# A three-layer perceiver kernel on one NeuronCore: a reordered prologue with query halves, row copies waited for by head group, and products of zeros on TensorE

## The chip, the cores and the metric

The kernel runs on one core of a Trainium2 chip. The metric is the device time of one execution in microseconds (us), on that one core. Half a per cent, about 2.2 us here, is what a measurement of this kernel can tell from no change.

## What is computed

Three layers act on `x` (8 batches, 64 rows, 256 columns). The first one is the one that matters here, since it holds most of the time and all of the change:

```python
def _L0_xattn_ref(x, mem, W_kv, W_q, W_proj, b_proj):
    kv = (mem @ W_kv).reshape(B, Nkv, 2, HEADS, HEAD_DIM)      # 16 heads of 16
    k = kv[:, :, 0].transpose(0, 2, 1, 3)
    v = kv[:, :, 1].transpose(0, 2, 1, 3)
    q = (x @ W_q).reshape(B, Nq, HEADS, HEAD_DIM).transpose(0, 2, 1, 3)
    attn = jnp.einsum('bhqd,bhkd->bhqk', q, k) * SCALE
    attn = jax.nn.softmax(attn, axis=-1)
    out = jnp.einsum('bhqk,bhkd->bhqd', attn, v)
    return out.transpose(0, 2, 1, 3).reshape(B, Nq, C) @ W_proj + b_proj
...
x = x + _L0_xattn_ref(_layernorm(x), ctx_1024, ...)    # ctx_1024: 8 batches x 1601 keys x 256
x = x + _L0_attn_ref(_layernorm(x), ...)               # self attention over 64 rows
x = x + _L0_ffn_ref(_layernorm(x), ...)                # top half of the rows by a gate, attention
```

## The kernel before

The cross attention goes batch by batch. Each batch has a **preparation** (its keys and values are projected, and the largest score of each query is found) and an **attention phase** of 26 steps (scores, exponentials, product with the values). The phase of batch b also holds the preparation of batch b+1. Only the preparation of batch 0 has nothing to lie beside: this is the **prologue**, written out by `preparation()` as one list of steps which all engines walk in the same order. Each engine does its part of a step and waits on semaphores. The steps of the prologue are:

- **G(mh)**: TensorE projects half of the queries (fp32, two matmuls of 128x512, which the trace records as four) into one PSUM bank; ScalarE writes their high part `q_hi` (two activations), VectorE their low part `q_lo` (two operations). 24 DMAs then copy 32-row pieces of both into `q_stack_all`, three for each of eight **head groups** g (two heads each).
- **K(mh, c, ahead)**: six matmuls project 128 key columns (half mh of the heads) for chunk c of four chunks of 401 or 400 keys, into one of two PSUM buffers `pj`; ScalarE copies the high part to `k_hi`, and **D(K...)** is VectorE's low part `k_lo`, which frees the buffer. "ahead" means chunks of the next batch. The six matmuls need the rounding rest `ctx_lo` of the context, and `w_kv_lo` of the weights.
- After the four chunks of a half mh, SyncE's queue issues 12 DMAs (three for each head group) that copy 32-row pieces of `k_hi` and `k_lo` into `k_stack`.
- **W(v)** and **V(v)**: three matmuls each, together the values of one tile of 128 keys; ScalarE and VectorE (**D(V, v)**) take them out as for K.
- **Q**: ScalarE copies the batch's queries from `q_stack_all` to `q_stack`.
- **A(u)**: unit u of 32 (head group u // 4, key chunk u % 4): one matmul of 401 columns into one of two PSUM banks (`max_banks`), of which VectorE takes the maximum (`unit_max`). The bank of u is free for u+2 after that.
- **M** joins the maxima (VectorE, three small operations), and **T** brings them into the query operand (8 small matmuls, one ScalarE copy). Then the first scores of batch 0 can be computed.

In the kernel before, both G steps stand first, then eight K chunks, six value tiles, and the query copy Q for all head groups. Then come the 32 units, with the remaining seven value tiles and four K chunks of batch 1 spread between them. Unit 0 waits for all 24 query copies and for all twelve copies of the keys' first half:

```python
if u == 0:
    pe.wait_ge(qcur_ready, n + 1)
if u % (UNITS // 2) == 0:
    pe.wait_ge(ks_ready[2 * u // UNITS], 16 * KD * (n + 1))
```

Half of the query copies (head groups 0 to 3) are issued by SyncE's queue ahead of the key copies, the other half by GpSimd. The loads go out on SyncE's queue in the order x, constants, w_kv, context of batch 0, context of batch 1. The second and third layer (the tail, after 350 us) are untouched.

Of the kernel before, what the change touches and what calls it, by code (L numbers as in the profile page):

```python
# [9 lines left out]
AHEAD = 4  # L10
# [9 lines left out]
V_FIRST = 6  # L20
# [54 lines left out]
def preparation():  # L75


    chunks = [(mh, c) for mh in range(2) for c in range(4)]
    steps, late = [("G", 0), ("G", 1)], []
    for s in [("K",) + c + (False,) for c in chunks] + [("V", v) for v in range(V_FIRST)]:  # L80
        steps += ([("W", s[1])] if s[0] == "V" else []) + [s] + late
        late = [("D",) + s]
    steps += late + [("Q",)]

    more = [m for v in range(V_FIRST, 13) for m in (("W", v), ("V", v), ("D", "V", v))]
    more += [m for c in chunks[:AHEAD] for m in (("K",) + c + (True,), ("D", "K") + c + (True,))]
# [30 lines left out]
def perceiver_layer(nc, x, ctxT, w_kv, w_q, w_proj, vecs, w_attn, w_ffn, consts, ms_rows, out):  # L117
# [27 lines left out]
    with ctx:  # L145
# [32 lines left out]
        ident16 = sb("ident16", [128, 128], f16)  # L178
        x_sb = sb("x_rows", [128, NT, D])
# [184 lines left out]
        def query_rows(eng, g, done):  # L364

            eng.wait_ge(ql_ready, 2 * (g // 4) + 2)
            part = slice(32 * (g % 4), 32 * (g % 4) + 32)
            for row, src in ((0, q_hi), (32, q_hi), (64, q_lo)):
                eng.dma_start(Qall[row:row + 32, g, :, :], src[part, g // 4, :, :]).then_inc(done, 16)
# [4 lines left out]
        def _(sp):  # L374
            sp.dma_start(x_sb[:, :, :], x.rearrange("(t p) d -> p t d", p=128)).then_inc(ld_x, 16)
            sp.dma_start(CN[:, :], consts).then_inc(ld_const, 16)
            sp.dma_start(wkv32[:, :, :], w_kv.rearrange("(c p) n -> p c n", p=128)).then_inc(ld_wkv, 16)
            sp.dma_start(ctx32[0][:, :, :], ctxT[0].rearrange("c p k -> p c k")).then_inc(ctx_ld[0], 16)
            sp.dma_start(ctx32[1][:, :, :], ctxT[1].rearrange("c p k -> p c k")).then_inc(ctx_ld[1], 16)

            def key_operand(b, n, nb, mh):
# [3 lines left out]
                for g in range(4):  # L385
                    part = slice(32 * g, 32 * g + 32)
                    for row, src in ((0, Kh), (32, Kl), (64, Kh)):
                        sp.dma_start(Ks[nb][row:row + 32, 4 * mh + g, :],
                                     src[part, mh, :]).then_inc(ks_ready[mh], 16)
# [34 lines left out]
        def _(pool):  # L424
            for i in range(2):
                pool.memset(Vs[i][:, :, :, 32:33], WS).then_inc(fills, 1)
            pool.memset(epsc[:, :], EPS).then_inc(fills, 1)
# [739 lines left out]
```

## Time and profile before

| | us |
|---|---|
| median of 3 runs (431.37 to 433.55) | 432.54 |
| the profiled execution | 432.43 |
| its span, first to last instruction | 430.5 |
| prologue: start to the first scores of batch 0 | 61.63 |
| of it: start to unit 0 | 36.59 |
| of it: unit 0 to the maxima's joining (M) | 22.68 |
| of it: M, T and the operand copy | 2.36 |

The mean TensorE clock granted over the span is 0.948 of full speed. Engines are called PE (TensorE), DVE (VectorE), ACT (ScalarE), POOL (GpSimd) and SP (SyncE) in the profile; "q" behind a name is its instruction queue, where DMAs are issued. The duration of a matmul record runs on into the next one's, so that a rate is read from one start to the next.

### The profile page before, as it was taken

To read this page: it belongs to the slowest core of one execution; us is meant where nothing else is said; L and a number is where in the kernel's file an instruction comes from. 1 tells how busy PE (TensorE), PEld (TensorE's weight loads), DVE (VectorE), ACT (ScalarE), POOL (GpSimd) and SP (SyncE) were. 2 spreads that over 40 slices of the span, in tenths; PEclk is the share of its full clock that TensorE was granted. 3 is DMA by queue.
4 is the path that set the end of the run, shared out by engine and by line. 5 is a ranking of instruction groups with operands and counts; after the bars stand their busy time and mean duration, and the time that the engine had idled before them with its cause. 6 is when DMAs were issued, how large, how long until landed. Compare 5 with 4: busy or idle time off the path is not lost.

```text
span 430.5 us, 10716 instructions
## 1 busy us (share of the span) xinstructions
PE 374.2 (87%) x4360; PEld 268.7 (62%) x4360; DVE 340.2 (79%) x737; ACT 228.0 (53%) x469; POOL 204.9 (48%) x193
## 2 busy tenths in 40 slices
PE   1896879999999999999999999999997977874977
PEld 1343336776867677677667767776776754563855
DVE  3545967997998799799889988997897857958453
ACT  2442247557656755765676577557656841130440
POOL 2590215873693488169547816960474624202000
PEclk9996999999999999999999999999998879988597
DMA  8476955125604640660445056203600000000001
GB/s 307 165 195 154 332 198 137 39 77 161 144 7 155 139 93 12 201 153 23 154 110 121 2 179 150 59 3 87 145 3 2 2 2 0 2 0 1 2 2 50
DMA packets 15161, 40.51 MB, mean 94 GB/s; under 512 B 3780, under 2 KB 5444, under 8 KB 15108
## 3 DMA queue, kind: packets, MB, share of 16 engines
q1 hardware_dynamic: 14456, 38.78, 32.0%
q0 software_dynamic: 384, 0.79, 0.8%
q8 instruction: 34, 0.56, 0.5%
q10 hardware_dynamic: 272, 0.26, 0.2%
q14 instruction: 15, 0.12, 0.1%
HBM read 18.04 MB, written 0.52 MB: 43 GB/s over the span
## 4 chain that ended last, share of the span: by engine, by line
DVE 47%; PE 41%; ACT 5%; issue 4%; DMA 1%; POOL 1%; DVEq 0%; POOLq 0%
DVE unit_max L834 26%; PE pj L1096 16%; DVE probs_lo L361 5%; DVE v_stack L828 5%; PE bank L1035 3%; PE acc_banks L1057 3%; PE max_banks L1110 3%; DVE k_lo L823 2%; PE pj L891 2%; PE max_banks L891 2%; PE bank L891 2%; DVE neg_max_hilo L841 2%; ACT probs L585 2%; PE acc_banks L891 1%; PE bank L1067 1%
## 5 line engine op out<-in xcount | busy, mean ns | idle before, releaser
L361 POOL TENSOR_TENSOR probs_lo<-probs 128x512 f16<-128x512 f32 x120 | 133.0, 1113 | 115.9 <-ACT probs L585 113.6
L585 ACT ACTIVATE probs<-bank 128x512 f32<-128x512 f32 (+1 forms) x208 | 123.3, 596 | 63.9 <-PE bank L1035 62.9
L834 DVE TENSOR_REDUCE unit_max<-max_banks 128x1 f32<-128x401 f32 x256 | 133.7, 566 | 9.0 <-PE max_banks L1110 8.7
L1110 PE MATMUL max_banks<-k_stack,q_stack 96*128 96x401 f16 x256 | 87.4, 345 | 11.2 <-DVE unit_max L834 7.1
L361 DVE TENSOR_TENSOR probs_lo<-probs 128x512 f16<-128x512 f32 (+1 forms) x88 | 72.7, 835 | 15.5 <-ACT probs L585 15.4
L1035 PE MATMUL bank<-q_stack,k_stack 98*128 98x128 f16 (+1 forms) x832 | 82.2, 222 | 1.4 <-ACT q_stack L627 1.1
L1057 PE MATMUL acc_banks<-v_stack,probs 128*128 128x65 f16 (+1 forms) x832 | 73.4, 193 | 3.4 <-DVE probs_lo L361 1.9
L1060 PE MATMUL acc_banks<-v_stack,probs_lo 128*128 128x33 f16 (+1 forms) x832 | 70.3, 179 | 0.0
L1035 PEld LDWEIGHTS bank<-q_stack,k_stack 98*128 98x128 f16 (+1 forms) x832 | 60.2, 100 | 14.3 <-ACT q_stack L627 1.3
L1057 PEld LDWEIGHTS acc_banks<-v_stack,probs 128*128 128x128 bf16 (+1 forms) x832 | 61.8, 98 | 8.8 <-DVE probs_lo L361 2.9
L1096 PE MATMUL pj<-w_kv_hi,ctx 128*128 128x256 f16 (+1 forms) x208 | 58.1, 279 | 5.6 <-DVE k_lo L823 5.0
L1060 PEld LDWEIGHTS acc_banks<-v_stack,probs_lo 128*128 128x128 f16 (+1 forms) x832 | 55.1, 97 | 9.9
L1096 PE MATMUL pj<-w_kv_hi,ctx_lo 128*128 128x256 f16 (+1 forms) x208 | 57.3, 275 | 0.0
L1096 PE MATMUL pj<-w_kv_lo,ctx 128*128 128x256 f16 (+1 forms) x208 | 57.2, 275 | 0.0
L612 ACT ACTIVATE v_stack<-pj 128x256 f16<-128x256 f32 (+1 forms) x104 | 40.4, 389 | 30.3 <-PE pj L1096 29.8
L823 DVE TENSOR_TENSOR k_lo<-pj,k_hi 128x401 f16<-128x401 f32 (+1 forms) x64 | 36.5, 571 | 15.0 <-ACT k_hi L602 14.9
L828 DVE TENSOR_TENSOR v_stack<-pj,v_stack 128x256 f16<-128x256 f32 (+1 forms) x104 | 43.1, 414 | 3.9 <-ACT v_stack L612 3.3
L602 ACT ACTIVATE k_hi<-pj 128x401 f16<-128x401 f32 (+1 forms) x64 | 32.3, 504 | 25.2 <-PE pj L1096 25.2
L1096 PE MATMUL pj<-ctx,w_kv_hi 128*128 128x400 bf16 (+1 forms) x128 | 43.8, 342 | 2.0 <-DVE k_lo L823 1.5
L1110 PEld LDWEIGHTS max_banks<-k_stack,q_stack 96*128 96x128 f16 x256 | 24.6, 96 | 30.5 <-DVE unit_max L834 19.4
L1096 PE MATMUL pj<-ctx,w_kv_lo 128*128 128x400 bf16 (+1 forms) x128 | 43.5, 340 | 0.0
L1096 PE MATMUL pj<-ctx_lo,w_kv_hi 128*128 128x400 f16 (+1 forms) x128 | 42.4, 331 | 0.0
(208 smaller groups left out, 431.2 us busy)
## 6 DMA issues: line engine op xcount, KB each, us to landing
ctx<-ctxT SPq DMA_DIRECT2D x8, 1601.0 KB, 6.8
k_stack<-k_hi SPq DMA_DIRECT2D x128, 100.1 KB, 2.2
k_stack<-k_lo SPq DMA_DIRECT2D x64, 100.1 KB, 2.2
w_attn_sb<-w_attn SPq DMA_DIRECT2D x1, 1024.0 KB, 7.7
w_ffn_sb<-w_ffn SPq DMA_DIRECT2D x1, 1024.0 KB, 10.1
vectors<-vecs SPq DMA_DIRECT2D x1, 896.0 KB, 5.5
q_stack_all<-k_stack SPq DMA_DIRECT2D x12, 64.0 KB, 3.0
q_stack_all<-k_stack POOLq DMA_DIRECT2D x12, 64.0 KB, 2.8
```

Source lines behind the costliest of these rows:

```text
L361: eng.tensor_tensor(out=Plo[0:kn, g, :], in0=P32[0:kn, g, :], in1=P32[0:kn, g, :].bitcast(bf16)[:, 1::2], op=ALU.subtract).then_inc(done, 1)
L585: act.activation(P32[0:kn, g, :], bank[i % 2][0:kn, :], ACT.Exp, bias=EXP_SHIFT, scale=EXP_SCALE).then_inc(exp_done, 1)
L602: act.activation(Kh[:, mh, EDGE[c]:EDGE[c + 1]], pj[:, 0:EDGE[c + 1] - EDGE[c]], ACT.Copy)\
L612: act.activation(Vs[nb][0:kn, kt, :, 0:32], pj[0:kn, 0:D].rearrange("p (g n) -> p g n", g=HP), ACT.Copy)\
L823: dve.tensor_tensor(out=Kl[:, mh, cols], in0=pj[:, 0:EDGE[c + 1] - EDGE[c]], in1=Kh[:, mh, cols], op=ALU.subtract).then_inc(pj_free, 1)
L828: dve.tensor_tensor(out=V[0:kn, kt, :, 33:65], in0=pj[0:kn, 0:D].rearrange("p (g n) -> p g n", g=HP), in1=V[0:kn, kt, :, 0:32], op=ALU.sub ...
L834: dve.tensor_reduce(m2[:, u // 4, u % 4:u % 4 + 1], ab2[:, u % 2, 0:UW], AX.X, ALU.max)\
L1035: last = pe.matmul(bank[i % 2][0:kn, 128 * q:128 * q + 128], Ks[j][0:98, g, 128 * kt:128 * kt + kn], Qcur[j][0:98, g, :, :].rearrange("p h ...
L1057: pe.matmul(o, P32[0:kn, r, 128 * q:128 * q + 128].bitcast(bf16)[:, 1::2], Vs[j][0:kn, kt, g, :], start=(kt == 0 and q == 0), stop=False, ...
L1060: last = pe.matmul(o[:, 0:33], Plo[0:kn, r, 128 * q:128 * q + 128], Vs[j][0:kn, kt, g, 0:33], start=False, stop=(kt == KT - 1), skip_group ...
L1096: last = pe.matmul(o, l, r, start=(k == 0 and s[0] != "V"), stop=(k == len(todo) - 1 and s[0] != "W"))
L1110: pe.matmul(ab2[:, u % 2, 0:UW], Qcur[nb][0:96, g, :, :].rearrange("p h q -> p (h q)"), Ks[nb][0:96, g, a:a + UW], start=True, stop=True). ...
```

## The change

The prologue's list is rewritten. Only half of the queries (G 0) stands ahead of the keys, and the other half lies between the third and the fourth K chunk; VectorE's part of G is a step of its own, L. Two value tiles instead of six stand ahead of unit 0; the other eleven lie whole (W and V together) between the units. `("Z", n)` is new: n products of a tile of zeros, 128x512 f16, written to the second of the two maximum banks. 26 of them stand at the very start of TensorE's program, 9 behind the transposes of x, 6 ahead of unit 0.

```diff
-    steps, late = [("G", 0), ("G", 1)], []
-    for s in [("K",) + c + (False,) for c in chunks] + [("V", v) for v in range(V_FIRST)]:
-        steps += ([("W", s[1])] if s[0] == "V" else []) + [s] + late
-        late = [("D",) + s]
-    steps += late + [("Q",)]
...
+    steps = [("Z", 9), ("G", 0), K[0], K[1], ("D",) + K[0], ("L", 0), K[2], ("D",) + K[1], ("G", 1), K[3], ("D",) + K[2],
+             ("D",) + K[3], K[4], ("L", 1), K[5], ("D",) + K[4], K[6], ("D",) + K[5], K[7], ("D",) + K[6],
+             ("W", 0), ("V", 0), ("D",) + K[7], ("W", 1), ("V", 1), ("D", "V", 0), ("Z", 6)]
+    more = [[("W", v), ("V", v)] for v in range(2, 13)] + [[k] for k in ahead]
+    late = [("D", "V", 1)]
     for u in range(32):
+        if u % 8 == 0:
+            steps.append(("Q", u // 8))
         steps.append(("A", u))
-        steps += more[len(more) * u // 32:len(more) * (u + 1) // 32]
-    return steps + [("M",), ("T",)]
+        for task in more[len(more) * u // 32:len(more) * (u + 1) // 32]:
+            steps += late + task
+            late = [("D",) + task[-1]]
+    return steps + late + [("M",), ("T",)]
```

The waits in front of the units go by head group, the query copy Q by pairs of groups:

```diff
-                    if u == 0:
-                        pe.wait_ge(qcur_ready, n + 1)
-                    if u % (UNITS // 2) == 0:
-
-                        pe.wait_ge(ks_ready[2 * u // UNITS], 16 * KD * (n + 1))
+                    if n == 0:
+                        if u % 8 == 0:
+                            pe.wait_ge(qcur_ready, u // 8 + 1)
+                        if u % 4 == 0:
+                            pe.wait_ge(ks_first[g], 48)
```

The loads and their rests: w_kv goes ahead of the constants; the context of batch 0 is loaded in two halves. Its rest `ctx_lo` is made by chunks, chunks 0 to 2 on VectorE and chunk 3 on GpSimd (before, one half of the columns' depth each, whole rows); the weights' high and low parts are made in two halves, keys first.

```diff
-            sp.dma_start(ctx32[0][:, :, :], ctxT[0].rearrange("c p k -> p c k")).then_inc(ctx_ld[0], 16)
+            for half in range(2):
+                cols = slice(EDGE[2 * half], EDGE[2 * half + 2])
+                sp.dma_start(ctx32[0][:, :, cols], ctxT[0].rearrange("c p k -> p c k")[:, :, cols])\
+                    .then_inc(ctx_first[half], 16)
```

All 24 query copies are issued by GpSimd, and SyncE's queue issues no query copies:

```diff
-            for g in range(G_SP):
-                query_rows(sp, g, q_sp)
             phase(-1, 0, 0, False)
...
-            for g in range(G_SP, HP):
-                query_rows(pool, g, q_pool)
+            for g in range(HP):
+                pool.wait_ge(ql_ready, 2 * (g // 4) + 2)
+                part = slice(32 * (g % 4), 32 * (g % 4) + 32)
+                for row, src in ((0, q_hi), (32, q_hi), (64, q_lo)):
+                    pool.dma_start(Qall[row:row + 32, g, :, :], src[part, g // 4, :, :]).then_inc(q_rows[g // 2], 16)
```

What the new order puts where is seen best on two engines. First TensorE at the start of its program. Before, from its first matmul on (L874 are the transposes of x, L1067 is G, L1096 with 401 columns the first K chunk):

```order
L874 MATMUL acc_banks<-consts_sb,k_stack 128x128 [waits xn_ready,ld_const]
L874 MATMUL acc_banks<-consts_sb,k_stack 128x128 [waits xn_ready] x7
L1067 MATMUL bank<-k_stack 128x512 [waits ld_wq,xnT_ready]
L1067 MATMUL bank<-k_stack 128x512 x3
L1096 MATMUL pj<-ctx,w_kv_hi 128x401 [waits pj_free,wl_ready,clo_ready]
```

And now (L895 are the products of zeros, L904 the transposes, L1098 is G, L1134 the K chunk):

```order
L895 MATMUL max_banks<-zeros 128x512 [waits zeros_ready]
L895 MATMUL max_banks<-zeros 128x512 x25
L904 MATMUL acc_banks<-consts_sb,k_stack 128x128 [waits xn_ready,ld_const]
L904 MATMUL acc_banks<-consts_sb,k_stack 128x128 [waits xn_ready] x7
L895 MATMUL max_banks<-zeros 128x512 x9
L1098 MATMUL bank<-k_stack 128x512 [waits ld_wq,xnT_ready]
L1098 MATMUL bank<-k_stack 128x512
L1134 MATMUL pj<-ctx,w_kv_hi 128x401 [waits pj_free,clo_dve,wl_ready]
```

26 and 9 products of zeros stand around the transposes, and two of G's four matmuls are gone from ahead of the first K chunk. Second, VectorE at the end of the prologue, before (L828 is D of a value tile, L834 the maximum of a unit, L823 D of a K chunk, L839 the first operation of M):

```order
L828 TENSOR_TENSOR v_stack<-pj,v_stack 65x8x32 [waits hi_done]
L834 TENSOR_REDUCE unit_max<-max_banks 128x1 [waits a_ready] x2
L823 TENSOR_TENSOR k_lo<-pj,k_hi 128x401 [waits hi_done]
L834 TENSOR_REDUCE unit_max<-max_banks 128x1 [waits a_ready] x2
L823 TENSOR_TENSOR k_lo<-pj,k_hi 128x400 [waits hi_done]
L834 TENSOR_REDUCE unit_max<-max_banks 128x1 [waits a_ready] x2
L823 TENSOR_TENSOR k_lo<-pj,k_hi 128x400 [waits hi_done]
L834 TENSOR_REDUCE unit_max<-max_banks 128x1 [waits a_ready] x2
L823 TENSOR_TENSOR k_lo<-pj,k_hi 128x400 [waits hi_done]
L839 TENSOR_REDUCE neg_max<-unit_max 128x8 [waits a_free]
```

And now, in the same order of names (L851, L857, L846, L862):

```order
L851 TENSOR_TENSOR v_stack<-pj,v_stack 65x8x32 [waits hi_done]
L857 TENSOR_REDUCE unit_max<-max_banks 128x1 [waits a_ready] x2
L846 TENSOR_TENSOR k_lo<-pj,k_hi 128x401 [waits hi_done]
L857 TENSOR_REDUCE unit_max<-max_banks 128x1 [waits a_ready] x2
L846 TENSOR_TENSOR k_lo<-pj,k_hi 128x400 [waits hi_done]
L857 TENSOR_REDUCE unit_max<-max_banks 128x1 [waits a_ready] x2
L846 TENSOR_TENSOR k_lo<-pj,k_hi 128x400 [waits hi_done] x2
L862 TENSOR_REDUCE neg_max<-unit_max 128x8 [waits a_free]
```

The last K chunk of batch 1 now stands behind the last unit, so that two `k_lo` operations follow the last maximum instead of one.

## Rows read from the trace of the kernel before

**Rows 1.** The page: TensorE's granted clock, in tenths, in 40 slices of 10.76 us.

```profile
PEclk9996999999999999999999999999998879988597
```

**Rows 2.** Stretches of the prologue: start:end, length; busy PE, PEld, DVE, ACT, POOL; clock.

```profile
28.07:36.59 8.52, 4.77 (x37) 3.08 (x38) 3.12 (x7) 3.68 (x8) 4.22 (x2) 0.97 0.66 157
36.59:59.27 22.68, 19.60 (x98) 9.74 (x98) 20.48 (x43) 4.77 (x11) 4.73 (x6) 0.86 0.80 270
59.27:61.63 2.36, 0.61 (x8) 0.42 (x8) 0.53 (x4) 1.02 (x1) 0.00 (x0) 1.00 0.38 86
```

**Rows 3.** The chain that ended last, 8 to 30 us: start, length, what.

```profile
9.12 2.22 PE acc_banks L874 x8
...
11.37 0.60 ACT k_stack L507
...
12.02 5.46 PE bank L1067 x8
...
17.51 1.27 ACT k_stack L592 x2
...
18.81 1.41 DVE k_stack L813 x2
...
20.76 1.24 PE pj L1096 x6
...
22.02 0.52 ACT k_hi L602
...
22.56 0.59 DVE k_lo L823
```

**Rows 4.** TensorE in order of time (weight loads first, then matmuls).

```profile
14.74 0.34 PEld L1067 LDWEIGHTS bank<-k_stack 128*128 128x128 f32 x1 [0.52 <-issue]
15.59 0.19 PEld L1067 LDWEIGHTS bank<-k_stack 128*128 128x128 f32 x1 [0.51 <-issue]
...
36.59 0.83 PE L1110 MATMUL max_banks<-k_stack,q_stack 96*128 96x401 f16 x2 [3.08 <-issue]
...
42.75 0.34 PE L1096 MATMUL pj<-w_kv_hi,ctx 128*128 128x256 f16 x1
...
52.22 0.34 PE L1096 MATMUL pj<-ctx,w_kv_hi 128*128 128x401 bf16 x1
52.40 0.34 PE L1096 MATMUL pj<-ctx,w_kv_lo 128*128 128x401 bf16 x1
```

**Rows 5.** Who issues the row copies, SP's and GpSimd's queues in order of time.

```profile
18.52 7.75 SPq L369 DMA_DIRECT2D q_stack_all<-k_stack  x12
26.32 0.79 SPq L388 DMA_DIRECT2D k_stack<-k_hi  x1
...
33.70 0.59 SPq L388 DMA_DIRECT2D k_stack<-k_lo  x1
...
20.52 6.08 POOL L369 DMA_DIRECT2D q_stack_all<-k_stack  x12 [4.43 <-DVE k_stack L813]
```

**Rows 6.** The page: DMA issues, KB each, median us from issue to landing.

```profile
k_stack<-k_hi SPq DMA_DIRECT2D x128, 100.1 KB, 2.2
...
q_stack_all<-k_stack POOLq DMA_DIRECT2D x12, 64.0 KB, 2.8
```

**Rows 7.** The chain that ended last, 28 to 62 us.

```profile
37.41 0.64 PE pj L1096 x3
...
48.33 0.33 DVE v_stack L828
48.66 1.50 DVE unit_max L834 x3
...
54.22 0.49 DVE k_lo L823
```

**Rows 8.** Groups of like instructions, 9 to 62 us: busy, mean ns, idle before.

```profile
L834 DVE TENSOR_REDUCE unit_max<-max_banks 128x1 f32<-128x401 f32 x32 | 17.2, 569 | 4.4 <-PE max_banks L1110 4.4
...
L665 DVE TENSOR_TENSOR ctx_lo<-ctx 128x1601 f16<-128x1601 f32 x1 | 1.8, 1831 | 0.5 <-DMA ctx<-ctxT 0.5
```

More of the change, by code:

```diff
@@ L178, in perceiver_layer @@
         ident16 = sb("ident16", [128, 128], f16)
+        zeros = sb("zeros", [128, 512], f16)
         x_sb = sb("x_rows", [128, NT, D])
@@ L362, in probs_rest, with first_ctx_lo @@
                               in1=P32[0:kn, g, :].bitcast(bf16)[:, 1::2], op=ALU.subtract).then_inc(done, 1)
[L364 to L369, printed above, removed]
+        FIRST_LO = {clo_dve: (0, 1, 2), clo_pool: (3,)}
+        def first_ctx_lo(eng, chunk, done):
+            cols = slice(EDGE[chunk], EDGE[chunk + 1])
+            eng.wait_ge(ctx_first[chunk // 2], 16)
+            for c in range(2):
+                eng.tensor_tensor(out=ctx_lo[0][:, c, cols], in0=ctx32[0][:, c, cols],
+                                  in1=ctx32[0][:, c, :].bitcast(bf16)[:, 2 * cols.start + 1:2 * cols.stop:2],
+                                  op=ALU.subtract).then_inc(done, 1)
         block = ctx.enter_context(nc.Block())
@@ L388, in key_operand @@
                         sp.dma_start(Ks[nb][row:row + 32, 4 * mh + g, :],
-                                     src[part, mh, :]).then_inc(ks_ready[mh], 16)
+                                     src[part, mh, :]).then_inc(ks_first[4 * mh + g] if b == -1 else ks_ready[mh], 16)
             def phase(b, n, nb, load):
@@ L503, in _ @@
             act.wait_ge(ld_wkv, 16)
-            act.activation(Wkv[:, :, :], wkv32[:, :, :], ACT.Copy, scale=WS).then_inc(wh_ready, 1)
+            for m in range(2):
+                cols = slice(D * m, D * m + D)
+                act.activation(Wkv[:, :, cols], wkv32[:, :, cols], ACT.Copy, scale=WS).then_inc(wh_ready, 1)
             for c in range(2):
@@ L596, in step @@
                     p, pj = pj_of(s, n, nb)
-                    if (mh, c) == (0, 0) and not (isinstance(n, int) and n == 0):
-                        for half_of_heads in range(2):
-                            act.wait_ge(ks_ready[half_of_heads], 16 * KD * n)
+                    if c == 0 and n == 1:
+                        for g in range(4):
+                            act.wait_ge(ks_first[4 * mh + g], 48)
+                    if c == 0 and n > 1:
+                        act.wait_ge(ks_ready[mh], 16 * KD * (n - 1))
                     act.wait_ge(pj_ready, p + 1)
@@ L660, in _, with first_w_lo @@
                                   ALU.subtract, ALU.mult).then_inc(xn_ready, 1)
[L661 to L666 removed]
+            def first_w_lo(m):
+                cols = slice(D * m, D * m + D)
+                dve.wait_ge(wh_ready, m + 1)
+                dve.scalar_tensor_tensor(out=Wkv_lo[:, :, cols], in0=wkv32[:, :, cols], scalar=WS, in1=Wkv[:, :, cols],
+                                         op0=ALU.mult, op1=ALU.subtract).then_inc(wl_ready, 1)
+            first_w_lo(0)
+            for chunk in FIRST_LO[clo_dve]:
+                first_ctx_lo(dve, chunk, clo_dve)
+            first_w_lo(1)
             chain = [0]
@@ L868, in _, with idle_products @@
             pe.sem_inc(pv_done, 4)
+            def idle_products(count):
+                for _ in range(count):
+                    pe.matmul(ab2[:, 1, :], zeros[:, 0:128], zeros[:, :], start=True, stop=True)
+            pe.wait_ge(zeros_ready, 1)
+            idle_products(26)
             pe.wait_ge(ld_const, 16)
```

64 lines of the change are left out of this document (37 added, 27 removed).

## The prediction

> **What bounds the kernel now.** I read the granted clock first. It is full from slice 5 on until the tail, and one slice of the early part stands out: the fourth (from 32.3 to 43.0 us) has a 6 [rows 1]. The windows over the prologue say the same: 0.97 in the stretch that ends with the first unit, and 0.86 over the units [rows 2]. The change touches nothing behind the first scores of batch 0 but a few waits that had long been satisfied, so the question is only when those first scores start: at 61.63 us now. The prologue has three stages.
>
> *From the start to unit 0, 36.59 us.* The chain that ended last [rows 3] shows the reader a single thread. The transposes of x start at 9.12 as soon as the first normalised rows are there, and take 2.22 us; ScalarE copies (0.60), and then both halves of G take 5.46 us on TensorE, at half clock until 15.59, where the weight loads drop from 0.34 to 0.19 us [rows 3, 4]. ScalarE (1.27) and VectorE (1.41) take out the second G before VectorE can free the first `pj` buffer. From 20.76 on K chunks go in pairs, each pair as long as TensorE 1.24, ScalarE 0.52, VectorE 0.59 and the two steps between: 23.20 - 20.76 = 2.44 us for two, by the same pattern [rows 3]. But VectorE and TensorE are through with what stands ahead of unit 0 long before 36.59: in the stretch from 28.07 to 36.59 TensorE is busy 4.77 of 8.52 us [rows 2]. Unit 0 is preceded by 3.08 us in which TensorE had nothing [rows 4]. What it waits for is in SyncE's queue: twelve query copies take 18.52 to 26.3, only then go the key copies out, the twelfth at 33.70 + 0.59 = 34.3, and one takes 2.2 us to land: 36.5 [rows 5, 6]. So the transfers set unit 0, and the queue's issuing time of about 0.6 us each is what makes them late.
>
> *Unit 0 to M, 22.68 us.* VectorE is busy 20.48 of it [rows 2], and it is the bound: a maximum takes 0.50 us from start to start (1.50 for three), D of a value tile 0.33, D of a K chunk 0.49 [rows 7]. That makes 32 x 0.50 + 7 x 0.33 + 4 x 0.49 = 20.3. The other 2.4 are waits of VectorE. The whole group of maxima idled 4.4 us for TensorE, of which some 2.7 is the wait for unit 0 itself [rows 8]. The rest lies where TensorE still runs at half clock, until 42.75, after its idle time [rows 4], and beside the K chunks.
>
> *M, T and the copy, 2.36 us* [rows 2]. Not changed.
>
> **The change, step by step.** I lay out the new order with the durations above.
>
> *Products of zeros, 26.* GpSimd fills the tile behind two other fills. I take 2.2 us for it being ready, from its first instruction at 0.7 and three fills of about half a microsecond each (estimate). At half clock 3 matmuls of 256 columns take 0.64 us, so 512 columns take 0.43; at full clock 401 columns take 52.40 - 52.22 = 0.18, so 512 take 0.23 [rows 7, 4]. When does the clock rise? The trace has two rises: 15.59, which is 6.5 us after TensorE's first work at 9.12 (3.6 after G's start at 12.02), and 42.75, which is 6.2 us after 36.59 [rows 3, 4]. For the end of the 26 that gives: rise 6.3 us on, at 8.5, 14.7 done and 11.3 x 0.23 = 2.6 left, so 11.1; rise 3.6 us on, at 5.8, 8.4 done and 17.6 x 0.23 = 4.0 left, so 9.8. The transposes could start at 9.12. So the zeros cost them 0.7 to 2.0 us; I take 1.3, a start at 10.4. At full clock they take half of 2.22, 1.1, so 11.5, about where they ended before (11.34).
>
> The Trainium skill (TensorE: Matmul & The Clock Gate, Part 1: The HAM clock gate) gives start to start N ÷ 1.2 GHz on the cold array and N ÷ 2.4 GHz plus 2.5 ns on the warm one, 427 and 216 ns for 512 columns. By that page the 26 would end 0.2 us earlier than by the rows; the two rates of the trace agree within 6%.
>
> *Nine more* take 2.0 us, to 13.5, and cover ScalarE's two copies (the second ends at about 12.2). G 0 could start at 12.2 without them, so they cost 1.3 us on the path. G 0 is half of G at full clock: 2 of 4 matmuls, 4 records at 0.43 (from 5.46 = 4 x 0.855 + 4 x 0.43, with the rise in the middle, plus the first's start-up) = 1.7 us, to 15.2. So **K 0 starts at 15.2, instead of 17.3**. The data is there: VectorE is through with the normalised rows at about 9.9, half the weights' rest takes 0.6, and chunk rests of 401 elements at 1831/1601 ns each take 2 x 0.46 + start-up, 1.0 a chunk [rows 8], so chunk 0 is ready at 11.6, chunk 2 at 13.6. The later constants (w_kv now goes ahead of them) still land before 9.
>
> *Eight K chunks.* TensorE 15.2; ready 16.4; ScalarE first finishes G 0 (1.27, from 15.3 to 16.6), then K 0 to 17.1; D at 17.75; L 0 (1.41) to 19.2; D K1 19.7. TensorE does K 2 at 17.8, G 1 18.9 to 20.6, K 3 20.6 to 21.8; ScalarE is with G 1 until 22.0, K 3 22.5, D K3 at **23.1** (before: 24.2). L 1 to 24.5, D K4 25.05, K 6 from 25.1, D K6 27.45; K 7 from 26.2, D K7 28.5 (before: 29.1). V 0 27.5; V 1 needs D K7: 28.55 to 29.2. Six products of zeros at 0.23 are 1.3 us, to **30.5**. ScalarE's copy of a quarter of the queries lies beside them.
>
> *The transfers.* SyncE's queue has no query copies, so its first key copy goes out at 23.1, not 26.3. A head group is three issues, 2.0 us: group 0 is out at 25.2 and lands at 27.4, the second at 29.4, and so on; the last of all eight at about 41.3 with the pace of before (12 issues in the 8.0 us from 26.3 to 34.3). Unit 4g needs group g, and a group of units takes about 2.8 us, so the last is needed at 50. GpSimd issues 24 query copies at 6.08/12 = 0.51, twelve from 19.2 and twelve from 25.3 to 31.4, landing 2.8 later [rows 5, 6]; the first pair is there at 25.1, the last at 34.2 and needed by unit 24, at 47. None is on the path. So **unit 0 starts at 30.5 instead of 36.59**: 6.1 us gained.
>
> *The units.* VectorE's sum grows, since eleven value tiles and not seven stand there, and D V1: 32 x 0.50 + 12 x 0.33 + 4 x 0.49 = 21.9. The clock stays full: TensorE's longest gap ahead of it is about a microsecond, where it kept its clock before. So no half-clock waits: A(u+1) behind a whole value tile is ready 0.05 + 0.18 + 0.66 + 0.35 = 1.24 after the maximum of u-2, and VectorE then has 0.50 + 0.50 + 0.33 = 1.33 to do. Behind a K chunk it is ready at 1.64 against 1.49: I take 0.2 for each of three, 0.6. The last K chunk stands behind unit 31: ready 1.46 after the maximum of 29, ScalarE and VectorE 1.1, so M starts at +2.6 where VectorE's own work would end at +2.0: 0.6. From the first maximum at 30.85 that gives 21.9 + 1.2, so **M at 54.0 instead of 59.27**.
>
> *Elsewhere.* GpSimd's rest of batch 1's context moves to 31.4 to 37.1 and is first used at about unit 25. The tail's weights are issued 3 us earlier. The extra fill and the unused semaphores cost nothing. The tail's clock of 0.5 to 0.9 stands at other times; I take it as it is, with 1 us both ways.
>
> *Sum*, on the profiled execution: 432.43 - (59.27 - 54.0) = 432.43 - 5.3 = **427.1 us**. It ran 0.1 below the median of 432.54, so the same by the median: 427.2.
>
> **The rivals.**
>
> *The gain is smaller, 2.5 to 4 us.* The row copies by head group would not help if what is needed for group 0 comes with everything else of its half, as now: 23.1 + 12 x 0.65 + 2.2 = 33.1 instead of 30.5. Then the clock, idle since 29.2 apart from the zeros, is in question too. It costs 2.6 us: 429.8. The same size comes from a slow rise (0.6 later) with VectorE waiting 0.5 us at each K chunk and 0.1 at each of eleven value tiles (2.0). For it: GpSimd has a queue of 24 copies of which only twelve have been seen in a row, and SyncE's first key copy took 0.79 us to issue and not 0.59 [rows 5]. Against it: 3 us of slack on group 0, 5 us on the first pair. 429 to 430.5.
>
> *More gain, 7 us or more.* The clock rises early and the zeros end before the rows are there: K 0 at 14.2. And the units run at VectorE's bare sum. 427.1 - 1.0 - 0.8 = 425.3.
>
> *No change.* The clock rises late both times: the products of zeros end at 11.1 and the units begin at half clock nonetheless, because the K stage has gaps. VectorE's sum is 1.6 us longer anyway. 427.1 + 0.7 for the zeros + 1.3 for VectorE's waits at half clock (half of the 2.4 above) + 2.6 for the copies = 431.7.
>
> *Slower: products of zeros do not raise the clock.* Zeros make no signal change, and the trace shows only rises behind real data. Then 26 take 11.2 us at half clock, to 13.4; the transposes 2.2, to 15.6; nine more 3.9, to 19.5; G 0 3.4, to 22.9. K 0 starts 7.7 us later than in my sum, and M at 61.7: 434.9. It decides as soon as TensorE's early train is more than 5.3 us longer than I have it. For it: no row has a product of zeros. Against: nothing in the rows ties the rise to values. The Trainium skill (the same page, Part 1) describes the gate as watching how busy the array is, and lists zeroed inputs as running unthrottled under another limiter; by it this rival falls away.
>
> **How the numbers follow.** Forecast (gain of 4 to 7 us): 0.70. More: 0.07. Smaller gain: 0.13. No change: 0.05. Slower: 0.05. Half a per cent is 2.2 us, about what a measurement of this kernel can tell from no change: 0.90 faster by more, 0.05 within, 0.05 slower. Range: down to 425.0 (the case of more gain), up to 430.0 (into the smaller gain); 0.15 is left out above and a little below. It also takes in the bounds of the zeros' cost (0.7 to 2.0) and of the tail's clock.
>
> **What would show it.** In the changed profile: clock full in every slice of the prologue; transposes at 10.4 and ended by 11.5; G 0 at 13.5; K 0 at 15.2; first key copy on SyncE's queue at 23.1; unit 0 at 30.5, preceded by products of zeros and not by idle time; VectorE busy 22 of some 23.2 us from there; M at 54.0, behind two `k_lo`; first scores 2.36 later, at 56.4; every phase as long as before. It would be wrong if zeros do not raise the clock, if G 0 waits for the zeros longer than 2 us, or if VectorE waits for row copies between the units.

## The result, and the profile after

| | us | ratio to before |
|---|---|---|
| before, 9 runs | 432.85 (431.37 to 434.94) | |
| changed, 9 runs | 429.56 (428.39 to 430.65) | 0.9924, 95% interval 0.9902 to 0.9946 |
| predicted | 427.2 (425.0 to 430.0) | |

The change is 3.3 us faster, in the stated range, where 5.3 was forecast. (Ratios below leave out as slow a run that is over 1.5% above the fastest of its kernel, which concerns two of the six with early query copies, 430.45 and 430.55.) The profiled execution took 429.88, its span is 428.1: 2.4 us less than before's. Where the time came from and where it went is read from the same events in both traces. T is the set of eight small matmuls which bring a batch's maxima into its query operand.

| event | before | predicted | after | gain so far |
|---|---|---|---|---|
| K 0 on TensorE | 17.3 | 15.2 | 14.97 | 2.3 |
| first key copy issued | 26.32 | 23.1 | 22.87 | 3.5 |
| unit 0 | 36.59 | 30.5 | 30.14 | 6.5 |
| M starts | 59.27 | 54.0 | 54.15 | 5.1 |
| first scores of batch 0 | 61.63 | 56.4 | 57.69 | 3.9 |
| T of batch 1 | 96.55 | - | 94.67 | 1.9 |
| T of batch 2 | 135.24 | - | 133.36 | 1.9 |
| last operation of the last phase starts | 351.14 | - | 349.59 | 1.6 |

Up to M the forecast is met within 0.4 us at each event. Then 3.2 us go: 1.2 between M and the first scores, 2.0 in phase 0. Behind it only 0.3 more goes until the tail, which gives back 0.9.

TensorE in order of time, changed kernel (columns as in [rows 4]): the products of zeros, the transposes, nine more, G 0, K 0, six more, units 0 and 1, T, the first scores.

```profile
2.24 8.35 PE L895 MATMUL max_banks<-zeros 128*128 128x512 f16 x26 [2.24 <-POOL zeros L439]
10.43 1.04 PE L904 MATMUL acc_banks<-consts_sb,k_stack 128*128 128x128 f32 x8
11.31 2.10 PE L895 MATMUL max_banks<-zeros 128*128 128x512 f16 x9
13.25 1.88 PE L1098 MATMUL bank<-k_stack 128*128 128x512 f32 x4
14.97 0.34 PE L1134 MATMUL pj<-ctx,w_kv_hi 128*128 128x401 bf16 x1
...
28.84 1.46 PE L895 MATMUL max_banks<-zeros 128*128 128x512 f16 x6
30.14 0.51 PE L1152 MATMUL max_banks<-k_stack,q_stack 96*128 96x401 f16 x2
...
55.57 1.01 PE L1159 MATMUL max_banks<-ident,neg_max_hilo 128*2 128x128 f16 x8 [2.49 <-DVE neg_max_hilo L866]
57.69 0.61 PE L1063 MATMUL bank<-q_stack,k_stack 98*128 98x128 f16 x4 [1.11 <-ACT q_stack L646]
```

The zeros raise the clock: 26 take 8.35 us, which is less than the 11.2 at half clock, and the transposes behind them take 1.04 where they took 2.22 [rows 3]. Unit 0 starts right behind products of zeros, with no idle time, where it had 3.08 us of it [rows 4]. The last two rows show the loss. TensorE sat idle for 2.49 us ahead of T (before, 1.66), T took 1.01 instead of 0.61, and the first scores 0.61 instead of 0.40: half clock. The page's row of the granted clock has its low slice (a 6) not over the first units any more (32.3 to 43.0 us) but over M, T and the first scores (53.5 to 64.2 us; compare [rows 1]):

```profile
PEclk9999969999999999999999999999998878997686
```

The busy time by windows says how far it reaches. The columns are the stretch, its length, the busy time and number of operations of PE, PEld, DVE, ACT and POOL, the granted clock, the share of the DMA engines and GB/s:

```profile
54.15:57.69 3.54, 1.01 (x9) 0.73 (x9) 1.29 (x4) 1.02 (x1) 1.34 (x2) 0.66 0.95 311
57.69:62.00 4.31, 4.31 (x19) 2.44 (x20) 1.73 (x3) 1.59 (x3) 0.00 (x0) 0.50 0.76 176
62.00:94.67 32.67, 30.81 (x405) 23.01 (x404) 29.48 (x60) 20.36 (x42) 23.75 (x20) 1.00 0.26 65
```

Windows of the kernel before: the same stretch of phase 0 had twice the matmuls at full clock.

```profile
61.63:66.00 4.37, 4.37 (x36) 2.84 (x37) 2.44 (x4) 3.19 (x6) 0.53 (x1) 1.00 0.57 130
```

19 matmuls in 4.31 us against 36 in 4.37, with TensorE busy throughout both: that is the 2.0 us of phase 0. Why the idle time ahead of T is longer is seen on VectorE and GpSimd, in order of time, changed kernel:

```profile
53.66 0.58 DVE L846 TENSOR_TENSOR k_lo<-pj,k_hi 128x400 f16<-128x400 f32 x1 [0.31 <-ACT k_hi L620]
54.15 0.18 DVE L862 TENSOR_REDUCE neg_max<-unit_max 128x8 f32<-128x32 f32 x1
54.36 0.47 DVE L864 TENSOR_SCALAR neg_max_hilo<-neg_max 128x8 f16<-128x8 f32 x1
54.87 0.65 DVE L866 SCALAR_TENSOR_TENSOR neg_max_hilo<-neg_max,neg_max_hilo 128x8 f16<-128x8 f32 x1
```

```profile
53.54 1.27 POOL L495 TENSOR_TENSOR w_attn_sb<-w_attn_sb,vectors 128x512 f32<-128x512 f32 x1 [3.14 <-DMA w_ffn_sb<-w_ffn]
54.76 0.73 POOL L497 TENSOR_TENSOR vectors<-vectors 128x256 f32<-128x256 f32 x1
```

M's first operation took as long as before (0.18). Its second and third took 0.47 and 0.65 us where they took 0.17 each before, and each ends when one of GpSimd's two operations on the tail's weights does (54.81, 55.49). Before, GpSimd was through with those two at 56.6, and M started at 59.27. M was moved 5.1 us earlier and the weights, whose loads are the queue's next work, only 1.1: they now meet. The Trainium skill (SBUF — State Buffer, section SBUF: two separate sides) describes a port pair that GpSimd shares with some operations of VectorE, those with two inputs in SBUF among them, as an exclusive lock held for a whole instruction; the rows of the second and third operation agree with it.

### The profile page after: what moved, and what is told of

Its sections match the earlier page's. It is cut to its first block, busy times and chain, and to the rows that moved or that the text cites. A ratio compares the mean times of both kernels' runs of the same rounds, so it can differ in the third digit from the quotient of the medians.

```text
span 428.1 us, 10828 instructions
## 1 busy us (share of the span) xinstructions
PE 380.7 (89%) x4401; PEld 271.5 (63%) x4401; DVE 341.4 (80%) x743; ACT 228.1 (53%) x473; POOL 210.6 (49%) x207
## 4 chain that ended last, share of the span: by engine, by line
PE 45%; DVE 45%; ACT 5%; issue 4%; POOL 1%; DVEq 0%; POOLq 0%
DVE unit_max L857 24%; PE pj L1134 18%; DVE probs_lo L368 5%; DVE v_stack L851 4%; PE bank L1063 4%; PE max_banks L1152 3%; PE acc_banks L1085 3%; PE max_banks L895 3%; DVE k_lo L846 2%; PE pj L919 2%; PE max_banks L919 2%; DVE neg_max_hilo L864 2%; ACT probs L602 2%; PE bank L919 1%; ACT k_hi L620 1%
## 5 line engine op out<-in xcount | busy, mean ns | idle before, releaser
L857 DVE TENSOR_REDUCE unit_max<-max_banks 128x1 f32<-128x401 f32 x256 | 133.5, 566 | 7.1 <-PE max_banks L1152 6.9
L1152 PE MATMUL max_banks<-k_stack,q_stack 96*128 96x401 f16 x256 | 85.2, 338 | 8.4 <-DVE unit_max L857 6.2
L1134 PE MATMUL pj<-w_kv_hi,ctx 128*128 128x256 f16 (+1 forms) x208 | 57.3, 276 | 5.2 <-DVE k_lo L846 5.0
L1134 PE MATMUL pj<-w_kv_hi,ctx_lo 128*128 128x256 f16 (+1 forms) x208 | 56.5, 272 | 0.0
L1134 PE MATMUL pj<-w_kv_lo,ctx 128*128 128x256 f16 (+1 forms) x208 | 56.4, 271 | 0.0
L846 DVE TENSOR_TENSOR k_lo<-pj,k_hi 128x401 f16<-128x401 f32 (+1 forms) x64 | 36.6, 571 | 19.3 <-ACT k_hi L620 18.2
L620 ACT ACTIVATE k_hi<-pj 128x401 f16<-128x401 f32 (+1 forms) x64 | 32.3, 505 | 26.2 <-PE pj L1134 26.2
L1134 PE MATMUL pj<-ctx,w_kv_hi 128*128 128x400 bf16 (+1 forms) x128 | 44.6, 349 | 1.7 <-DVE k_lo L846 1.2
L851 DVE TENSOR_TENSOR v_stack<-pj,v_stack 128x256 f16<-128x256 f32 (+1 forms) x104 | 43.1, 414 | 1.5 <-ACT v_stack L630 0.9
L1134 PE MATMUL pj<-ctx,w_kv_lo 128*128 128x400 bf16 (+1 forms) x128 | 44.2, 345 | 0.0
L1134 PE MATMUL pj<-ctx_lo,w_kv_hi 128*128 128x400 f16 (+1 forms) x128 | 43.0, 336 | 0.0
L1152 PEld LDWEIGHTS max_banks<-k_stack,q_stack 96*128 96x128 f16 x256 | 24.5, 96 | 26.3 <-DVE unit_max L857 16.1
```

Of the source, the lines that this page charges most:

```text
L620: act.activation(Kh[:, mh, EDGE[c]:EDGE[c + 1]], pj[:, 0:EDGE[c + 1] - EDGE[c]], ACT.Copy)\
L846: dve.tensor_tensor(out=Kl[:, mh, cols], in0=pj[:, 0:EDGE[c + 1] - EDGE[c]], in1=Kh[:, mh, cols], op=ALU.subtract).then_inc(pj_free, 1)
L851: dve.tensor_tensor(out=V[0:kn, kt, :, 33:65], in0=pj[0:kn, 0:D].rearrange("p (g n) -> p g n", g=HP), in1=V[0:kn, kt, :, 0:32], op=ALU.sub ...
L857: dve.tensor_reduce(m2[:, u // 4, u % 4:u % 4 + 1], ab2[:, u % 2, 0:UW], AX.X, ALU.max)\
L1134: last = pe.matmul(o, l, r, start=(k == 0 and s[0] != "V"), stop=(k == len(todo) - 1 and s[0] != "W"))
L1152: pe.matmul(ab2[:, u % 2, 0:UW], Qcur[nb][0:96, g, :, :].rearrange("p h q -> p (h q)"), Ks[nb][0:96, g, a:a + UW], start=True, stop=True). ...
```

## The experiments

"T of batch 1" is the measure of the trace; it holds all of the prologue and phase 0 and nothing of the tail.

| kernel | median | ratio to before, interval | unit 0 | M | first scores | T of batch 1 |
|---|---|---|---|---|---|---|
| changed | 429.56 | 0.9924 (0.9902 to 0.9946) | 30.14 | 54.15 | 57.69 | 94.67 |
| zeros before T | 428.06 | 0.9906 (0.9880 to 0.9932) | 29.7 | 53.72 | 56.46 | 91.38 |
| GpSimd later | 428.48 | 0.9910 (0.9877 to 0.9943) | 30.0 | 54.02 | 56.38 | 91.31 |
| both | 427.25 | 0.9874 (0.9849 to 0.9898) | 29.9 | 53.87 | 56.61 | 91.54 |
| early query copies (ratio from four of six runs) | 426.89 | 0.9843 (0.9804 to 0.9882) | 29.7 | 52.44 | 54.80 | 90.45 |
| no zeros | 430.99 | 0.9943 (0.9921 to 0.9966) | 31.03 | 55.06 | 58.46 | 95.73 |
| few zeros | 428.66 | 0.9898 (0.9866 to 0.9930) | 30.40 | 54.43 | 57.12 | 94.39 |
| key waits by half | 434.75 | 1.0030 (1.0007 to 1.0053) | 35.60 | 61.04 | 63.40 | 99.87 |
| before, GpSimd copies | 433.76 | 1.0012 (0.9988 to 1.0036) | 36.87 | 59.10 | 61.46 | 98.73 |
| before, zeros | 433.98 | 1.0009 (0.9983 to 1.0034) | 36.51 | 57.81 | 60.17 | 96.44 |
| before, zeros twice | 432.60 | 0.9980 (0.9951 to 1.0009) | 38.14 | 59.44 | 61.80 | 96.73 |
| three edits | 426.04 | 0.9831 (0.9797 to 0.9865) | 29.8 | 52.53 | 55.27 | 90.20 |
| three edits, denser | 425.88 | 0.9837 (0.9804 to 0.9869) | 29.52 | 51.76 | 54.11 | 90.21 |

**What falls in the wait for T.** Zeros before T:

```diff
-    return steps + late + [("M",), ("T",)]
+    return steps + late + [("M",), ("Z", 10, "ring"), ("T",)]     # into a free bank
```

> The changed kernel, with ten more products of zeros on TensorE between the last K chunk and T, written to a free bank. Theory A (the clock falls in the 2.5 us in which TensorE waits for M, and phase 0 pays for it): the clock is full from 53 to 62 us, T takes 0.6 instead of 1.0 us, the first scores start about 0.4 earlier (57.3), and the eight small matmuls of T of batch 1 come 2.4 us earlier than the 94.67 of the changed kernel, at 92.3; time about 427.2. Rival B (phase 0 is longer because of transfers or GpSimd's work that now falls beside it): T of batch 1 stays within 0.5 of 94.3 and the time within 0.5 of the changed kernel's.

TensorE, in order of time:

```profile
52.49 2.32 PE L895 MATMUL bank<-zeros 128*128 128x512 f16 x10
54.74 0.61 PE L1159 MATMUL max_banks<-ident,neg_max_hilo 128*2 128x128 f16 x8
56.46 0.40 PE L1063 MATMUL bank<-q_stack,k_stack 98*128 98x128 f16 x4 [1.11 <-ACT q_stack L646]
```

T is at full clock and T of batch 1 comes 3.3 us earlier; 0.4 of that was there at unit 0, and 0.4 is a collision with GpSimd that was milder in this execution. Of the rest, 0.4 is T and 2.1 is phase 0. Theory A holds, rival B falls: nothing was taken out of phase 0, and it is 34.92 us from the first scores to T of batch 1, as in the kernel before (96.55 - 61.63). Five of the six runs are from 427.69 to 428.27 us with a mean granted clock of 0.956; the sixth is at 430.50 with 0.948, and without a trace of it, it stays open where it lost its clock.

GpSimd's weights work held back:

```diff
             pool.wait_ge(ld_tw, 48)
+            pool.wait_ge(m_rows, 1)
```

> The changed kernel, with GpSimd's two operations on the tail's weights held back until T's copy is done. If they slow VectorE's last two operations of M (0.49 and 0.66 us instead of 0.18 each), M is 0.8 us shorter and TensorE's wait before T 1.7 instead of 2.5 us; then the clock may be kept too, as it was in the kernel before with 1.66 us, and the gain is 0.8 + 0.4 + 2.0 = 3.2 us (426.4). If only the collision goes and the clock still falls: 0.8 us. If GpSimd is not the cause of the long M: nothing.

VectorE, in order of time:

```profile
54.02 0.17 DVE L863 TENSOR_REDUCE neg_max<-unit_max 128x8 f32<-128x32 f32 x1
54.23 0.17 DVE L865 TENSOR_SCALAR neg_max_hilo<-neg_max 128x8 f16<-128x8 f32 x1
54.44 0.17 DVE L867 SCALAR_TENSOR_TENSOR neg_max_hilo<-neg_max,neg_max_hilo 128x8 f16<-128x8 f32 x1
```

TensorE, same stretch:

```profile
54.67 0.61 PE L1160 MATMUL max_banks<-ident,neg_max_hilo 128*2 128x128 f16 x8 [1.71 <-DVE neg_max_hilo L867]
```

M is short, the wait 1.71, the clock kept, T of batch 1 3.4 us earlier. So the collision alone made the wait long enough in these two traces. Over all runs it is less clear-cut. A run's mean granted clock comes in steps of 0.004. The seven runs of this kernel were at 0.956 (426.85, 427.06, 427.19 us), 0.952 (428.48, 428.92) and 0.948 (430.41, 430.68): one step is about 1.7 us here. The nine runs of the changed kernel were all at 0.948 or 0.952. My reading is that with a wait of 1.7 us the clock is kept in some executions and not in others; the traces further down show both after 1.66 us, but for these seven runs it is argued and not shown, since the mean holds the tail too. Both edits together:

> Both: ten products of zeros before T, and GpSimd's weights work held back. If the two causes add: first scores at 56.5, T of batch 1 at 91.5, time 426.4. If holding back GpSimd alone already keeps the clock, this one is no faster than that one, or up to 0.5 slower for the ten products, which last 2.2 us against a wait of 1.7.

All six runs are at 0.956, from 425.97 to 427.80, and the interval (0.9849 to 0.9898) lies below the changed kernel's (0.9902 to 0.9946). So the collision, the wait before T and the half clock after it cost the change some 2 us, which the two edits together take back. What each gives alone is shown by the traces only: the intervals of both single edits reach into the changed kernel's. The trace of the pair is 0.2 us behind the single edit, as expected for ten products that last longer than M.

**The units.** Query copies three units earlier:

```diff
-        if u % 8 == 0:
-            steps.append(("Q", u // 8))
+        if u in (0, 5, 13, 21):
+            steps.append(("Q", (u + 3) // 8))
```

> The changed kernel, with the second to fourth query copy of ScalarE three units earlier (before units 5, 13 and 21 instead of 8, 16 and 24). My reading: in ScalarE's order each copy stands behind the high part of a value tile, which TensorE makes just before the unit that needs the copy, so VectorE waits 0.27, 0.27 and 0.76 us. Then units 0 to M take 22.7 us instead of 24.0, and the time falls by 1.3 us. Rival: the copies wait for their rows from the transfers; then the waits stay or grow.

In the changed kernel, TensorE's rows ahead of units 8, 16 and 24:

```profile
35.40 0.34 PE L1152 MATMUL max_banks<-k_stack,q_stack 96*128 96x401 f16 x1 [0.60 <-ACT q_stack L641]
...
40.95 0.52 PE L1152 MATMUL max_banks<-k_stack,q_stack 96*128 96x401 f16 x2 [0.60 <-ACT q_stack L641]
...
46.99 0.52 PE L1152 MATMUL max_banks<-k_stack,q_stack 96*128 96x401 f16 x2 [0.78 <-ACT q_stack L641]
```

These waits are gone, and 22.7 us from unit 0 to M is met. Over all runs the ratio of the medians is 0.9874, against 0.9901 for the zeros before T and 0.9911 for GpSimd later; it looks like the largest single step, but so few runs do not separate the three. M (52.44 to 53.0) is now over before GpSimd's weights are there, so it meets no collision either, and its profile has the full clock. Its runs spread most, from 424.03 at 0.960 to 430.55 at 0.948. That this is because nothing holds the clock before T is likely, but no trace of a late run shows it.

**What the products of zeros are worth.** None at all:

```diff
-            idle_products(26)
...
-    steps = [("Z", 9), ("G", 0), ...   ("D", "V", 0), ("Z", 6)]
+    steps = [("G", 0), ...   ("D", "V", 0)]
```

> The changed kernel without any product of zeros (26, 9 and 6 gone). My reading: the zeros buy the transposes and G 0 the full clock but stand ahead of them for as long. Without them the transposes run from 9.1 to 11.3 as before the change, G 0 from 12.0 to 15.5 at half clock, K 0 starts at 15.5 instead of 15.0, unit 0 at about 30.2 instead of 30.1: the time is within 1 us of the changed kernel's. Rival (the zeros carry the gain): K 0 at 17 or later, or the K stage at half clock, and at least 2 us slower than the changed kernel.

```profile
9.45 2.21 PE L903 MATMUL acc_banks<-consts_sb,k_stack 128*128 128x128 f32 x8 [9.45 <-DVE k_stack L678]
12.34 3.78 PE L1097 MATMUL bank<-k_stack 128*128 128x512 f32 x4 [0.69 <-ACT k_stack L524]
```

G 0 ran to 16.1 at half clock, K 0 came 0.9 us later than with the zeros (15.91) and unit 0 0.9 later. The ratio is 0.2% behind the changed kernel's, and the intervals overlap: the zeros are worth about 1 us, not the change's gain. With 18 and no others:

> The changed kernel with 18 products of zeros at the start instead of 26, none behind the transposes and none ahead of unit 0. If the zeros cost what I put them at (1.3 us ahead of the transposes, 1.3 behind them): transposes at 9.3 to 10.5, G 0 at 11.9, K 0 at 13.6, unit 0 at about 28.8 and M about 1.4 us earlier than in the changed kernel, at 52.7; that is ahead of GpSimd's weights work, so M is short, the clock is kept and the time falls to about 426. Rival: with the wait between transposes and G 0 the clock falls, or VectorE's rests of the context set K 0, and unit 0 stays at 30.

```profile
2.24 5.40 PE L895 MATMUL max_banks<-zeros 128*128 128x512 f16 x18 [2.24 <-POOL zeros L439]
9.96 1.64 PE L904 MATMUL acc_banks<-consts_sb,k_stack 128*128 128x128 f32 x8 [2.32 <-DVE k_stack L678]
12.34 3.40 PE L1098 MATMUL bank<-k_stack 128*128 128x512 f32 x4 [0.74 <-ACT k_stack L524]
```

The first rival came true: 18 end at 7.6, the rows come at 9.96 in this execution, and behind 2.32 us of idle time G 0 is at half clock (3.40 instead of 1.88). Unit 0 came 0.3 us later and not 1.3 earlier. The 1.3 us that I put down as the cost of the nine products buys the clock of G 0, 1.5 us. The profiled execution was the slowest of six (430.89); the median, 428.66, is 0.9 under the changed kernel's with overlapping intervals, so 26, 9 and 6 products are not shown to be worth more than 18 and none.

**The transfers.** Key waits by half again, the rest of the change kept:

```diff
-                        if u % 4 == 0:
-                            pe.wait_ge(ks_first[g], 48)
+                        if u % 16 == 0:
+                            for group in range(g, g + 4):
+                                pe.wait_ge(ks_first[group], 48)
```

> The changed kernel with the key copies waited for by halves again (units 0 and 16 wait for four head groups each), the rest unchanged. The twelfth key copy goes out at about 31 and lands at about 33.3 instead of group 0's third at 27.5: unit 0 at 33.3 instead of 30.1, and TensorE is idle for 3 us ahead of it, so its clock falls as it did in the kernel before. About 3 us for the wait, 1 for the clock; the fall before T is there already: time 432 to 433. If the waits by head group are worth nothing, the time is unchanged.

TensorE at unit 0, and in the next block three issues in SyncE's queue:

```profile
35.60 0.83 PE L1153 MATMUL max_banks<-k_stack,q_stack 96*128 96x401 f16 x2 [5.79 <-DMA k_stack<-k_hi]
```

```profile
22.37 0.60 SPq L402 DMA_DIRECT2D k_stack<-k_hi  x1
...
31.11 1.63 SPq L402 DMA_DIRECT2D k_stack<-k_lo  x1
32.79 1.23 SPq L402 DMA_DIRECT2D k_stack<-k_hi  x2
```

Unit 0 is 5.5 us later than in the changed kernel, not 3.2, and the time is above before's (434.75 against 433.61 in the same series): without this wait nothing of the gain is left. The step is larger than expected because the issues are slower. The twelfth goes out at 32.79, 10.4 us after the first. In the kernel before, this is the twelfth, 8.0 us after the first at 26.32 [rows 5]:

```profile
34.33 1.23 SPq L388 DMA_DIRECT2D k_stack<-k_hi  x2
```

The other side of it, the kernel before with `G_SP = 0`:

> The kernel before, with all 24 query copies issued by GpSimd and none by SyncE's queue. By my chain the first key copy then goes out when the fourth k_lo is done, at 24.2 instead of 26.3, the twelfth at 32.2, and unit 0 starts at 34.4 instead of 36.6. TensorE's wait before it is about 1 us instead of 3.1, so its clock stays full: 1.3 us more. M at about 55.8, time 3 to 3.5 us under before. If TensorE's order and not the transfers set unit 0, it stays at 36.6.

SyncE's queue, and in the next block ScalarE's copy of the queries and TensorE at unit 0:

```profile
24.61 0.59 SPq L388 DMA_DIRECT2D k_stack<-k_hi  x1
...
28.05 2.61 SPq L388 DMA_DIRECT2D k_stack<-k_hi  x2
...
33.71 2.11 SPq L388 DMA_DIRECT2D k_stack<-k_hi  x2
```

```profile
34.20 1.04 ACT L620 ACTIVATE q_stack<-q_stack_all 96x1024 f16<-96x1024 f16 x1
...
36.87 0.83 PE L1108 MATMUL max_banks<-k_stack,q_stack 96*128 96x401 f16 x2 [2.99 <-issue]
```

The first key copy goes out 1.7 us earlier, and unit 0 starts no earlier. That was the outcome named for TensorE's order, but TensorE was idle for 2.99 us ahead of unit 0 and ScalarE's copy had ended at 35.24, so it still waits for transfers: the twelfth key copy goes out at 33.71, only 0.6 us earlier than before, and unit 0 starts 3.2 us behind it, where it was 2.3. GpSimd issues 24 query copies from 18.9 to 30.9 here. From 18 to 36 us some of SyncE's issues take 0.6 us and others 1.3 to 2, and a key copy's median landing is 3.2 us where it was 2.3 in the same stretch. That GpSimd's issues are the cause is not shown: the two from 33.71, 2.11 us, are slow though GpSimd had issued its last, and the kernel before has two in 1.97 us at 31.68. To move copies to another queue gave nothing by itself.

**The clock in the kernel before.** 14 products of zeros in its wait for unit 0:

```diff
-    steps += late + [("Q",)]
+    steps += late + [("Q",), ("Z", 14)]
```

> The kernel before, with 14 products of zeros on TensorE in its 3.1 us wait for unit 0 and nothing else. The clock then stays full from 33 us on, unit 0 stays at 36.6, and the units from 36.6 to M take 1.3 us less than 22.7 (VectorE's waits at half clock). Time about 431.1 on before's 432.4. If products of zeros did not count for the clock, nothing changes.

```profile
33.24 3.19 PE L1106 MATMUL max_banks<-zeros 128*128 128x512 f16 x14
36.51 0.50 PE L1117 MATMUL max_banks<-k_stack,q_stack 96*128 96x401 f16 x2
...
58.46 0.61 PE L1124 MATMUL max_banks<-ident,neg_max_hilo 128*2 128x128 f16 x8 [1.66 <-DVE neg_max_hilo L846]
60.17 0.61 PE L1038 MATMUL bank<-q_stack,k_stack 98*128 98x128 f16 x4 [1.11 <-ACT q_stack L630]
```

The units are 1.4 us shorter, as expected. Then the clock falls before the first scores (0.61 us and not 0.40), which it did not in the trace of before with the same 1.66 us of waiting, and T of batch 1 is where it was (96.44 against 96.55). The time is unchanged. With 7 more before T:

> The kernel before with 14 products of zeros ahead of unit 0 and 7 more (1.5 us) before T. In the run with the 14 alone the clock fell before T and took back the 1.3 us won in the units. With both, the clock stays full from 16 us into phase 0: units 1.3 us shorter, first scores at 60.2 and T of batch 1 at 95.1 (before: 96.55). Time 431 on before's 432.8. Rival: products of zeros do not hold the clock in this place either, and the time is before's.

Of twelve runs, seven are from 430.49 to 433.34 us (mean clock 0.955 to 0.960), five from 433.73 to 435.17 (0.949). The interval includes no change. The profiled execution is one of the five. All of its G ran at half clock (6.77 us instead of 5.46), so that unit 0 came at 38.14 and M at 59.44; behind that the granted clock is 1.00 up to the tail, and it is the tail that has less than elsewhere (0.80 from 320 us on, 0.83 in the kernel before). So a lower mean need not come from the wait before T, and how the other four lost their clock stays open.

**Together.** Early query copies, zeros before T, GpSimd later:

> The changed kernel with three edits that gave something each: query copies three units earlier, ten products of zeros before T, GpSimd's weights work held back until T's copy is done. If they add: units to M 22.7 us, M 0.55 us, no fall of the clock in any run; time about 425.5 in all runs, and the runs lie closer together than those with the early query copies alone (424.0 to 430.6). If the ten products last longer than M needs (2.2 against 1.7), 0.5 of it is lost.

All six runs are at 0.956, from 424.42 to 427.27: 1.7% under before. It is the fastest by its ratio, and steadier than the early query copies alone, from which the intervals do not separate it. Denser tasks:

> As the one with the three edits, but the fifteen tasks between the units are spread over the first thirty units, so that no K chunk stands behind the last unit; five products of zeros before T and three ahead of unit 0 instead of ten and six. M then no longer waits for the last k_lo: 0.6 us earlier, and unit 0 0.4 earlier (ScalarE's first query copy sets it). Time about 424.5 to 425. Rival: the denser K chunks make VectorE wait between the units, and the 0.6 is given back.

M is 0.8 us earlier and the first scores 1.2, and T of batch 1 is at the same 90.2. The six runs have mean clocks from 0.948 to 0.956, where the three edits all have 0.956: with five products TensorE still waited 0.88 us ahead of T. GpSimd shows the next bound, in order of time:

```profile
61.37 3.45 POOL L468 TENSOR_TENSOR ctx_lo<-ctx 128x801 f16<-128x801 f32 x2 [2.38 <-DMA ctx<-ctxT]
```

The load of batch 2's context stands behind the tail's weights in SyncE's queue and is now late for phase 0. That this is where all of the 1.2 us went was not tried.

## Why the prediction was right, and where it was not

The measured time lies within the range, 0.4 us from its upper end, and not in the gain of 4 to 7 us that had most of the chance. Two things of luck are in it. The range's upper part was put there mainly for waits on row copies and a late rise of the clock, and neither took the 3.2 us that were lost behind M; and the tail gave 0.9 us that no step of the sum accounts for.

- **What bounds unit 0** (transfers, through SyncE's queue): right. With the waits by half, unit 0 goes back to 35.6. My price for that rival, 2.6 us, was too low by half: I gave 12 copies 0.65 us each, and with all query copies on GpSimd's queue they took 0.9. I had also taken the eleventh copy's row (33.70) for the twelfth's.
- **Zeros, G 0, K 0**: right within 0.3 us. The start at 10.4 and K 0 at 15.2 were measured at 10.43 and 14.97. Products of zeros do raise the clock, so the slower rival is out. But I booked the nine products as a pure loss of 1.3 us; in the run with 18 and no others the clock of G 0 is lost.
- **K stage, unit 0 at 30.5**: right (30.14), and the first key copy at 23.1 (22.87).
- **Units, M at 54.0**: right in size (54.15), wrong in its parts. I gave 0.6 us to waits at the K chunks and 0.6 to the last one; measured, the K chunks cost 0.1 and the last one 0.3 (the row at 53.66), and VectorE waited 1.3 us for three query copies, which I had costed at nothing because their rows were there in time. They were; what was late was ScalarE, whose in-order program has a value tile's copy ahead of each.
- **"M, T and the copy, 2.36 us. Not changed" and "every phase as long as before"**: this is the step that failed. It was 3.54 us, and phase 0 took 36.98 instead of 34.92. I asked only whether GpSimd's work is done before its next user needs it, and not what it stands beside at its new time; and I took the clock of a stretch from the trace without asking what the wait ahead of it, already 1.66 us, does when it grows to 2.49. Added up, that is 1.2 + 2.0 = 3.2 us. Without it the sum of 5.3 would have been close: with both edits the ratio is 0.9874, 5.4 us under before (5.1 by the medians).
- **Tail**: 0.9 us shorter in the profiled execution, within the 1 us that I gave it. Why it is shorter stays open.

## What to carry to other kernels

When a piece of work is moved earlier as a whole, work on another queue does not move with it; list what each engine does at the new time, since two engines that were never side by side may now share a port. Cut a wait for many copies into waits for the pieces that the next instruction reads, before moving copies between queues: the first gave 5 us here, the second nothing. And treat TensorE's clock after a wait such as this one of 1.7 us as a matter that a single trace doesn't settle: compare times and mean clocks of all runs, remember that the mean holds every stage, and put products of zeros into the wait where it can't be shortened.

## What the runs showed of the hardware

- Products of a tile of zeros raise TensorE's clock: the transposes behind 26 of them took 1.04 us, without them 2.21. The 26, of 512 columns, took 7.1 to 8.4 us in eight executions of the same instructions, where by estimate all at half clock would be 11.2 (0.43 each) and all at full clock 5.6 (nine took 1.94 us from 11.31 to 13.25): the moment of the rise varies by more than a microsecond from run to run.
- After 1.66 to 1.71 us of waiting for M, T, and 1.11 for ScalarE's copy, the clock was kept in three traces (before, GpSimd later, early query copies) and lost in two (before with zeros, before with GpSimd copies). With the key waits by half, after 1.72 us, the first scores still took 0.40 us, but the granted clock was 0.67 from 63.4 to 66 us. In the single traces with 2.05 us (few zeros), 2.49 (changed) and 2.76 (no zeros) it was lost.
- The granted clock in the profile reads 1.00 before TensorE's first rise as well: from 12.00 to 15.59 us in the kernel before, where G's matmuls are half as fast as behind it. There the rate has to be read from the rows.
- A run's mean granted clock has steps of about 0.004, and a step goes with 1.2 to 1.8 us between runs of the same kernel.
- SyncE's queue issues most key copies in 0.6 us, and single ones in 1.3 to 2 us. There are more of these with all query copies on GpSimd's queue (the twelfth goes out 9.1 to 10.4 us after the first, and 8.0 in the kernel before).
- VectorE operations on 128x8 elements took 0.37 to 0.74 us instead of 0.17 beside GpSimd operations on data in SBUF.
